# Context chunks for attention: loaded in packed 32x32 squares and turned by VectorE, with the probabilities rounded ahead of the exponential

**Trace summary.** How to read it: one execution, slowest core, us unless ns; L and a number is a source line. 1 busy time by engine, 2 the same in 40 slices (tenths; PEclk the granted TensorE clock), 3 DMA queues, 4 the chain that set the end, 5 groups by cost and what they waited for, 6 DMA issues and landing times.

```text
span 1278.8 us, 17356 instructions
## 1 busy us (share of the span) xinstructions
PE 1203.6 (94%) x5953; PEld 985.3 (77%) x5953; DVE 910.0 (71%) x1847; ACT 493.8 (39%) x1091; POOL 327.9 (26%) x312
## 2 busy tenths in 40 slices
PE   7999999999999999999999999999999999926397
PEld 6787788888888888888788888888888888825275
DVE  7853577777777777775277777777777766797584
ACT  4211244444444444442433333333333352322252
POOL 4613122222111111212122222222222231824234
PEclk9999999999999999999999999999999999968699
DMA  7311010001000100120011011000100010104692
GB/s 259 108 34 33 1 67 34 34 33 66 33 33 33 66 33 33 34 108 1 3 65 34 34 37 61 33 33 35 64 33 33 34 66 34 67 1 173 208 352 105
DMA packets 29054, 81.25 MB, mean 64 GB/s; under 512 B 4383, under 2 KB 4415, under 8 KB 24912
## 3 DMA queue, kind: packets, MB, share of 16 engines
q1 hardware_dynamic: 25648, 70.69, 15.6%
q0 software_dynamic: 3360, 9.97, 2.2%
HBM read 74.35 MB, written 8.13 MB: 65 GB/s over the span
## 4 chain that ended last, share of the span: by engine, by line
PE 85%; DVE 9%; DMA 2%; POOL 1%; ACT 1%; issue 1%; SPq 0%; POOLq 0%; DVEq 0%; ACTq 0%
PE bank L456 38%; PE bank L607 28%; PE bank L464 5%; PE bank L594 4%; PE bank L819 2%; PE bank L691 2%; PE bank L660 2%; DMA zT<-in_L_ffn_expert_w_dram 1%; DVE probs L1301 1%; DMA spectra<-mixed,gather_rows 1%; POOL rows L1797 1%; DMA stage<-in_L_xattn_hW_dram 1%; PE bank L490 1%; DVE bnst L1157 1%; DVE h L1301 0%
## 5 line engine op out<-in xcount | busy, mean ns | idle before, releaser
L938 ACT ACTIVATE probs<-bank,nbias 128x512 f32<-128x512 f32 x128 | 88.1, 688 | 448.7 <-DVE nbias L1364 448.7
L1371 DVE TENSOR_TENSOR probsT<-bank,probsT 128x512 fp32r<-128x512 f32 x128 | 88.5, 692 | 176.3 <-ACT probsT L930 176.2
L607 PE MATMUL bank<-hl_A,probsT 128*128 128x512 f32 x768 | 195.1, 403 | 1.8 <-POOL hl_A L1679 1.8
L607 PE MATMUL bank<-hl_F,probsT 128*128 128x512 f32 x768 | 195.2, 403 | 1.2 <-POOL hl_F L1679 1.2
L456 PE MATMUL bank<-hl_B,hl_D 128*128 128x512 f32 x768 | 192.3, 399 | 0.0
L456 PE MATMUL bank<-hl_C,hl_D 128*128 128x512 f32 x768 | 191.5, 398 | 0.0
L607 PEld LDWEIGHTS bank<-hl_A,probsT 128*128 128x128 f32 x768 | 139.8, 189 | 30.9 <-issue 2.0
L607 PEld LDWEIGHTS bank<-hl_F,probsT 128*128 128x128 f32 x768 | 139.8, 189 | 30.2 <-issue 1.4
L1679 POOL TENSOR_TENSOR hl_F<-stage,hl_F 128x512 fp32r<-128x512 f32 x62 | 80.0, 1291 | 321.2 <-ACT hl_F L921 321.2
L456 PEld LDWEIGHTS bank<-hl_C,hl_D 128*128 128x128 f32 x768 | 140.2, 188 | 27.5
L1679 POOL TENSOR_TENSOR hl_A<-stage,hl_A 128x512 fp32r<-128x512 f32 x62 | 80.1, 1292 | 314.2 <-ACT hl_A L921 314.2
(11 more groups left out here) (386 smaller groups left out, 1750.3 us busy)
## 6 DMA issues: line engine op xcount, KB each, us to landing
stage<-in_ctx_dram SPq DMA_DIRECT2D x32, 1024.0 KB, 4.8
stage<-in_L_ffn_expert_w_dram SPq DMA_DIRECT2D x9, 1024.0 KB, 8.1
stage<-in_L_attn_in_w_dram SPq DMA_DIRECT2D x4, 1024.0 KB, 5.9
zT<-in_L_ffn_expert_w_dram SPq DMA_DIRECT2D x3, 1024.0 KB, 7.6
rows<-in_L_ffn_expert_w_dram SPq DMA_DIRECT2D x3, 1024.0 KB, 6.2
xb<-in_x_dram SPq DMA_DIRECT2D x2, 1024.0 KB, 13.3
spectra<-in_L_attn_in_w_dram SPq DMA_DIRECT2D x2, 1024.0 KB, 5.4
mixed<-xb SPq DMA_DIRECT2D x2, 1024.0 KB, 4.6
```

The source lines that it names most:

```text
L607: last = nc.tensor.matmul(obank[u % 2][:], probsT[u % 2][:, a, j, :], nat[b][par][:, c, j, :], start=(j == 0 and (a, c) == PASSES[0]), sto ...
L938: nc.scalar.activation(probs[u % 2][:], sbank[u % 2][:], ACT.Exp, bias=nbias[:, q:q + 1], scale=SCALE, accum_out=rsum[:, q:q + 1]).then_in ...
L1371: nc.vector.tensor_tensor(probsT[u % 2][:, 1], tbank[u % 2][:].rearrange("p (j q) -> p j q", j=T), probsT[u % 2][:, 0].bitcast(F32), ALU.s ...
```

**Old kernel.**

| what | value |
|---|---|
| time, median of 3 runs | 1282.33 us (1281.52 to 1282.80) |
| the profiled execution's own time | 1280.48 us |
| its span | 1278.8 us |
| TensorE matmul busy | 1203.6 us, 94% of the span |
| VectorE busy | 910.0 us, 71% |
| ScalarE busy | 493.8 us, 39% |
| GpSimd busy | 327.9 us, 26% |
| chain that ended last | TensorE 85%, VectorE 9%, DMA 2% |

**Computes.**

```python
def _L0_xattn_ref(history_features, combined_features, hW, hb, cW, cb, qW, qb, kW, kb, vW, vb, oW, ob):
    ...
    h = _lin(history_features, hW, hb)      # 2 x 512 x 512
    c = _lin(combined_features, cW, cb)     # 2 x 8192 x 512, from the context
    q, k, v = _lin(h, qW, qb), _lin(c, kW, kb), _lin(c, vW, vb)
    scores = jnp.einsum('bqf,bkf->bqk', q, k) * scale
    attn = jax.nn.softmax(scores, axis=-1)
    attn_out = jnp.einsum('bqk,bkf->bqf', attn, v)
    return _lin(attn_out + q, oW, ob)

x = x + _L0_xattn_ref(_layernorm(x, axis=-1), ctx_1024, ...)
```

**Patch.** The context is loaded a second time for the scores, as 32x32 squares packed so that 32 rows of partitions belong to one fourth of the feature dimension; VectorE turns the squares in place (`next_square`), ScalarE rounds the turned block from SBUF and GpSimd subtracts (`context_block`). TensorE's context transposes go, with the two PSUM banks that they used. The weights that meet the turned context are written in the order of the squares. The squares lie in `spectra` (batch 0) and in `xb` (batch 1), so `xb` is kept in DRAM meanwhile. ScalarE rounds the probabilities of step `u-1` ahead of the exponential of step `u`. GpSimd waits in each step for VectorE's row sum of step `u-2`.

```diff
+SQUARE = 32
+BLOCKS_OF_STEP = ((0, 1), (2,), (3,), ())
...
-        ctx_rows = ctx_in.rearrange("b (c p j) d -> (b c) p j d", p=P, j=T)
+        ctx_rows = ctx_in.rearrange("b (c j p) d -> (b c) p j d", p=P, j=T)
+        ctx_squares = ctx_in.rearrange("b (c i a) (j w) -> (b c) j a i w", c=NCH, a=SQUARE, j=T)
...
@@ SyncE, attention_loads
                 for c in range(2, NCH):
                     if c > 2:
-                        sp.wait_ge(cT_ready, blocks + T * (c - 2))
+                        sp.wait_ge(cT_split, blocks + T * (c - 2))
+                        load_squares(b, c)
                     sp.wait_ge(nat_split, base + T * (c - 1))
                     load(f"chunk{c}@{b}", ctx_rows[b * NCH + c])
...
+            def load_squares(b, c):
+                for j in range(T):
+                    sp.dma_start(square_rows[b][c % 2][SQUARE * j:SQUARE * (j + 1)], ctx_squares[b * NCH + c, j]
+                                 ).then_inc(in_squares[b][c % 2], 16)
...
             load("chunk0@0", ctx_rows[0])
+            sp.wait_ge(inbias_ready, 1)
+            for c in range(2):
+                load_squares(0, c)
+            sp.wait_ge(c0_split, T)
+            load_squares(0, 2)
             attention_loads(0)
...
+            put_x(0)
+            sp.wait_ge(x_put[0], 16)
+            load_squares(1, 1)
...
@@ TensorE
-                pe.wait_ge(in_stage[0], LANDED["chunk0@0"])
-                transposes("ctx0T.#@0", stage[0])
...
-                    turned(cbank[dd % 2], stage[par], dd).then_inc(cT_ready, 1)
...
                     for u in range(UN):
-                        if not (last and u >= T):
-                            context_block(t, u)
                         scores(t, u)
...
+                pe.wait_ge(c0_split, T * (b + 1))
...
-                pe.wait_ge(in_stage[0], LANDED["chunk0@1"])
-                transposes("ctx0T.#@1", stage[0])
...
@@ ScalarE
-                def context_block(t, u):
-                    par, dd = (u // T + 1) % 2, u % T
-                    act.wait_ge(cT_ready, t * UN + (blocks + u + 1))
-                    nc.scalar.activation(ctxT[par][:, 0, dd, :], cbank[dd % 2][:], ACT.Copy).then_inc(cT_hi, 1)
+                def context_block(t, u, dd):
+                    par, blocks_before = (u // T + 1) % 2, blocks + u // T * T
+                    act.wait_ge(cT_ready, t * UN + (blocks_before + dd + 1))
+                    if dd == 0:
+                        wait_pos(act, scores_ready, base, t * UN + u)
+                    nc.scalar.activation(by_squares(ctxT[par][:, 0].rearrange("p m n -> p (m n)"))[:, dd], squares[b][par][:, dd], ACT.Copy
+                                         ).then_inc(cT_hi, 1)
...
                         if not (last and u >= T):
-                            context_block(t, u)
-                        exponentials(t, u)
+                            for dd in BLOCKS_OF_STEP[u % T]:
+                                context_block(t, u, dd)
                         if not (first and u < 1):
                             turned_probs(*((t, u - 1) if u else (t - 1, UN - 1)))
+                        exponentials(t, u)
...
@@ VectorE
-                def context_block(t, u):
-                    par, dd = (u // T + 1) % 2, u % T
-                    dve.wait_ge(cT_hi, t * UN + (blocks + u + 1))
-                    nc.vector.tensor_tensor(ctxT[par][:, 1, dd, :], cbank[dd % 2][:], ctxT[par][:, 0, dd, :].bitcast(F32),
-                                            ALU.subtract).then_inc(cT_split, 1)
-
-                def sums(t, u):
+                def next_square(t, u):
+                    par, dd = ((u + 2) // T + 1) % 2, (u + 2) % T
+                    if dd == 0:
+                        dve.wait_ge(in_squares[b][par], t * (16 * T) + 2 * (16 * T))
+                    nc.vector.transpose(squares[b][par][:, dd], squares[b][par][:, dd]).then_inc(cT_ready, 1)
+
+                def row_sums(t, u):
...
                     nc.vector.scalar_tensor_tensor(lsum[:, col], lsum[:, col], alpha[:, col], rsum[:, col],
                                                    ALU.mult, ALU.add).then_inc(sums_updated, 1)
+
+                def weighed_rows(t, u):
...
                     for u in range(UN):
-                        if not (last and u >= T):
-                            context_block(t, u)
                         maxima(t, u)
...
                         if not (first and u < 2):
-                            sums(*((t, u - 2) if u >= 2 else (t - 1, u - 2 + UN)))
-
+                            row_sums(*((t, u - 2) if u >= 2 else (t - 1, u - 2 + UN)))
+                        if not (last and u + 2 >= T):
+                            next_square(t, u)
+                        if last and u >= T and b == 0:
+                            first_square(1, u - T)
+                        if not (first and u < 2):
+                            weighed_rows(*((t, u - 2) if u >= 2 else (t - 1, u - 2 + UN)))
...
@@ VectorE, preparation, behind add_to_x("qo0")
-                lo_jobs("ctx0T.#@0", ctxT[0])
+                for k in range(T):
+                    first_square(0, k)
+                first_lo(0)
...
@@ GpSimd
+                def context_block(t, u, dd):
+                    par, blocks_before = (u // T + 1) % 2, blocks + u // T * T
+                    pool.wait_ge(cT_hi, t * UN + (blocks_before + dd + 1))
+                    nc.gpsimd.tensor_tensor(by_squares(ctxT[par][:, 1].rearrange("p m n -> p (m n)"))[:, dd], squares[b][par][:, dd],
+                                            by_squares(ctxT[par][:, 0].rearrange("p m n -> p (m n)"))[:, dd].bitcast(F32), ALU.subtract
+                                            ).then_inc(cT_split, 1)
+
                 def trip(t, first, last):
                     for u in range(UN):
+                        if not (first and u < 2):
+                            pool.wait_ge(sums_updated, t * (2 * UN) + (2 * base + 2 * (u - 2) + 1))
                         if not (last and u + 2 >= UN):
                             natural(t, u)
+                        if not (last and u >= T):
+                            for dd in BLOCKS_OF_STEP[u % T]:
+                                context_block(t, u, dd)
```

More of the change, by code:

```diff
@@ L74 @@
              + tiles("ctx_to_v", "oWT") + ["key_row.0", "key_row.1", "x_bias", "key_bias"] + tiles("ctx_to_x", "qo0")
-             + tiles_at(0, "ctx0T") + ["ubias"] + tiles("qo1"))
+             + ["ubias"] + tiles("qo1"))
 KERNEL_JOBS = [f"{n}.{c}" for c in range(2) for n in ("Kar", "Kai", "Kcr", "Kci")]
 MID_JOBS = (tiles_at(0, "inT0", "pooledT", "inT1") + tiles("kernT") + tiles_at(0, "x_attn") + KERNEL_JOBS
-            + tiles_at(0, "normT", "u") + tiles_at(1, "ctx0T") + tiles_at(0, "z") + spectrum_jobs(0))
+            + tiles_at(0, "normT", "u", "z") + spectrum_jobs(0))
 MIX_JOBS = ["turned.0"] + [f"{n}.{g + (n == 'turned')}" for g in range(GROUPS) for n in ("turned", "mix")][:-2] + [f"mix.{GROUPS - 1}"]
@@ L88 @@
 AFTER = [JOB[f"inT0.0@{b}"] for b in range(B)]
-AHEAD = JOB["ctx0T.0@1"]
-BANK = [(n - AFTER[int(n >= AFTER[1])] + 6 + (T if AHEAD <= n < AFTER[1] else 0)) % NBANK for n in range(len(JOBS))]
+BANK = [(n - AFTER[int(n >= AFTER[1])] + 6) % NBANK for n in range(len(JOBS))]
 BEFORE = [max((m for m in range(n) if BANK[m] == BANK[n]), default=None) for n in range(len(JOBS))]
@@ L105 @@
 ROUNDED_KINDS = ("xT0", "xT1", "qWT", "x_to_q", "kWT", "q_to_ctx", "qc0", "vWT", "ctx_to_v", "oWT", "ctx_to_x",
-                 "pooledT", "inT0", "inT1", "outT", "ffnT", "normT", "ctx0T", "kernT", "turned")
+                 "pooledT", "inT0", "inT1", "outT", "ffnT", "normT", "kernT", "turned")
 ROUND = {name: k for k, name in enumerate(n for n in JOBS if kind(n) in ROUNDED_KINDS)}
@@ L235, in build @@
         bank = [ctx.enter_context(nc.psum_tensor(f"bank{n}", [P, 512], F32)) for n in range(NBANK)]
-        sbank, tbank, obank, cbank = bank[0:2], bank[2:4], bank[4:6], bank[6:8]
+        sbank, tbank, obank = bank[0:2], bank[2:4], bank[4:6]
+        square_rows = [[m.rearrange("p t n -> p (t n)").rearrange("p (i w) -> p i w", w=P) for m in pair] for pair in (
+            (yT, uT), (xb[:, 1], xb[:, 0]))]
+        squares = [[m.rearrange("p i (m c) -> p m i c", c=SQUARE) for m in pair] for pair in square_rows]
         in_x = [sem(f"in_x{b}") for b in range(B)]
@@ L272, in build @@
         cT_ready, cT_hi, cT_split = sem("cT_ready"), sem("cT_hi"), sem("cT_split")
+        c0_ready, c0_hi, c0_split = sem("c0_ready"), sem("c0_hi"), sem("c0_split")
+        in_squares = [[sem(f"in_squares{b}{n}") for n in range(2)] for b in range(B)]
+        x_put, x_back = ([sem(f"{n}{b}") for b in range(B)] for n in ("x_put", "x_back"))
         nat_hi, nat_split = sem("nat_hi"), sem("nat_split")
         pv_ready, sums_updated = sem("pv_ready"), sem("sums_updated")
+        x_kept = nc.dram_tensor("x_kept", [B, P, T * D], F32)
         mixed = nc.dram_tensor("mixed", [TOKENS, 2 * D], F32)
```

(101 more changed lines are left out.)

**Outcome.** The edit saved 4.4% of the run time.

The changed kernel takes 1226.99 us (median, 1223.36 to 1228.76) against 1282.57 us of the kernel before in the same comparison: ratio 0.9563, 95% interval 0.9539 to 0.9587, or 55.6 us less. The profiled execution took 1228.76 us with a span of 1227.0 us. TensorE is busy 94% of the span as before, VectorE 64% (71% before), GpSimd 39% (26%).

A forecast was written before the change was run, and what follows sets the result against it. TensorE was taken to bound the attention loops, if no other engine takes over the pace of about 6.09 us a step. 1282 - 46 (128 sets x 0.36) + 5 (start 4, middle 1) = 1241 us, between 1230 and 1262.

The forecast's parts named there:

- The main cause: Attention loops: TensorE work sets the pace almost throughout; taking out 128 sets of four context transposes saves 46 us.
- the price of a set: Attention loop: four context transposes hold TensorE 0.36 us, from 400.42 until the score product starts at 400.78.
- The 5 us charged for start and middle: Costs set against the 46 us: 4 us at the start, 1 us for the middle, both guesses.
- The late load: Start: squares load only after the input bias is made; 2 MB must land and be turned; 4 us charged.
- VectorE keeps up: Attention loop: VectorE needs 4 to 5 us of the 6.09 us a step that is left.
- the reason given: VectorE's 1.75 us update of zT shortens by up to 1 us once GpSimd starts behind the row sum.
- only adds slack: Attention loop: the reordering of probabilities was said to add nothing but slack; no time was given for it.
- VectorE's 4.9 us a step: Attention loop before the change: VectorE busy 24.54 us in five steps (32 us).
- The way to slower: Attention loops: two GpSimd subtractions hold up VectorE's transposition 2.6 us; about 7 us a step, some 1355 us; slower 0.09.

**Why the prediction was right in its direction and too small in its size.**

The forecast was 1241 us, 1230 to 1262; measured were 1227 us, 14 us under it.

**The main cause is the one named.** TensorE sets the pace of both attention loops, and the change takes the transposes of the context off it. With only these transposes put back, 120 sets whose results nobody used, the changed kernel took 1277.0 us instead of 1227.0: 50 of the 55.6 us. Most of the rest fits the sets ahead of the loops: each of the two stretches there held five sets (16 transposes in a row and the loop's first set) and got 2.3 and 2.2 us shorter. No run put those back.

**The step that failed is the price of a set.** It was read as 0.36 us, from the start of the first transposition to the start of the product behind it, and 128 x 0.36 = 46 us. A set costs 0.45 to 0.47 us. The kernel before shows it in two places that were not read. The last four steps of its loops have no set, and there a step, from one score product to the next, lasts 5.98 us; the timeline of its TensorE:

```profile
529.15 2.91 PE L456 MATMUL bank<-hl_C,hl_D 128*128 128x512 f32 x12
...
535.13 2.91 PE L456 MATMUL bank<-hl_C,hl_D 128*128 128x512 f32 x12
```

That is 6.45 - 5.98 = 0.47 us less than a step with a set. And ahead of its loop sixteen transposes stand in a row:

```profile
133.81 1.91 PE L464 MATMUL bank<-ident,stage 128*128 128x128 f32 x16
135.55 0.60 PE L566 MATMUL bank<-ident,inbias 128*128 128x128 f32 x4
```

From the first start to the start of the next transposes they last 1.74 us, 0.109 each, so four are worth 0.44 us. The distance from a short group to the next start leaves out the end of the group, which shows as a longer product behind (2.84 us instead of 2.75). Two runs bear this out: the same sets moved beside other transposes cost as much (1276.0 us), and doubled they made the step 0.43 us longer. At 0.45 to 0.47 us, 128 sets are 58 to 60 us instead of 46, which is 12 to 14 of the missing 14 us. On the TensorE page of the Trainium skill ("TensorE: Matmul & The Clock Gate", section "LDWEIGHTS (loading the stationary operand)") a weight load lasts its columns divided by 1.2, in ns, which would be an estimate of 107 ns for the 128 columns of each transposition. The spacing of 109 ns agrees with it, while the profile lists the weight loads of these transposes with a mean of 141 ns; that the weight load is what limits them was not tested here.

**The 5 us charged for start and middle were guesses, somewhat high and in the wrong place.** Up to the tail the kernel gained 56.0 us where 128 sets would give 58 to 60, so 2 to 4 us were lost. The late load was not what delayed TensorE: the first scores started 2.3 us earlier than before, without a gap. Each loop has 59 sets behind its first scores, worth 26.6 to 27.7 us; the second loop gave 26.6 us, the first only 24.9. Its loss came at the first product with the chunk; the timelines of TensorE, first the kernel before and then the changed one:

```profile
159.38 3.04 PE L607 MATMUL bank<-hl_A,probsT 128*128 128x512 f32 x12 [1.80 <-POOL hl_A L1679]
```

```profile
156.69 4.59 PE L643 MATMUL bank<-hl_A,probsT 128*128 128x512 f32 x12 [2.30 <-POOL hl_A L1776]
```

The product waits 2.30 us for GpSimd, which has more to subtract, instead of 1.80, and then takes 4.59 us instead of 3.04. From 158.0 to 159.5 us the granted clock is 0.50, the lower of the two levels of 1.2 and 2.4 GHz; during this product it was 1.00 before the change. That is 2.05 us in all. The lower clock does not come in every execution: without GpSimd's wait for the row sum the product also came behind 2.30 us of standstill, but took 3.05 us at a clock of 1.00. What decides it stays open.

**VectorE keeps up, but the reason given was incomplete.** The in-place transposition takes 0.70 us, as estimated from the subtraction that it replaces, and the update of zT fell from 1.75 to 0.75 us, as forecast for GpSimd's new place. But GpSimd's wait for the row sum did not do that alone: without the wait the update took 0.75 us too and the kernel 1225.6 us, and with the exponential put back ahead of the rounding it took 1226.0 us. Each order alone keeps GpSimd away from the update. With both undone the kernel took 1358.2 us: the update took 1.73 us, the row sum 0.75 us on average, VectorE waited 1.4 us a step for the rounding, and its round in the first loop was 7.46 us where GpSimd subtracts twice and 6.45 where it subtracts once, against TensorE's 5.98.

So the statement that the reordering "only adds slack" failed too. It or the wait is needed for any gain. Busy time hid this: VectorE's 4.9 us a step before the change left 1.5 us only on paper, as it also waited 1.4 us a step for ScalarE's rounded probabilities. The row of its waits in the kernel before (us in total, times, longest):

```profile
DVE probsT L1371 <- ACT probsT L930: 176.2, 126, 1.4
```

Together that made 6.3 of 6.45 us, so VectorE stood close to TensorE's pace already; the round of 6.45 us that was left with both orders undone, where GpSimd subtracts once, fits that. This changed neither the forecast time nor the measured one, since the changed kernel has both orders.

**The way to slower was a real one.** A VectorE held up by GpSimd until a step takes 7 us and the kernel 1355 us was named as the strongest rival; with both orders undone that is nearly what was measured. That the two times agree so closely is luck: that forecast put the delay on the transposition, which kept its 0.70 us, and what was held up was the update, the row sum and, in the second loop, the parts of the spectral product.

On the SBUF page of the Trainium skill ("SBUF — State Buffer", section "SBUF: two separate sides") VectorE and GpSimd share one pair of ports that one instruction holds to its end; a VectorE operation with two SBUF inputs asks for it against a GpSimd operation that reads SBUF. The trace agrees: the update and the row sum, which read several SBUF operands, got about 1 us longer beside a GpSimd subtraction that takes 1.29 us alone, and the transposition, with one such operand, did not.

**What to carry to other kernels.**

Price a group of short TensorE operations by comparing a step that has it with one that lacks it, or by a long row of the same operation, never by the distance to the next start: here that distance showed 0.36 of 0.45 us. Where the bottleneck gets faster, add each other engine's waits within a round to its busy time before calling the difference slack, and count what the other engine's traffic does to each of its operations. Two orderings that do the same job look worthless when undone singly; undo both before judging them.

**What the runs showed of the hardware.**

- Float32 transposes of 128x128 follow each other on TensorE at 0.109 us (16 in 1.74 us), although each is listed with a mean of 272 ns.
- A VectorE operation on 128x1 elements took 1.25 us instead of 0.21 beside a GpSimd subtraction; the subtractions were held up too, to 1.74 us from 1.29 for one.
- VectorE turns 128x512 float32 elements as 32x32 squares in place in 0.70 us, and does so beside GpSimd without delay.
